# Local attention: masking by a 0/1 product on VectorE in place of mask products on TensorE, with new list weights

## What was changed

The mask tile holds 1 and 0 in place of 0 and -1e30. TensorE no longer multiplies the mask. VectorE gets an operation `mk` between `ex` and `av`: on the masked columns of both heads, `min(P, 1e30) * mask`, in place in PB (256 or 512 elements a partition; the items of the first window with two masked pieces take two operations). `av` waits for `mk`. The list is told of `mk` with a duration of 0.17 or 0.24 us, the score products are told shorter, and the numbers in `urgent` are set anew. One wait is added ahead of the mean of a norm block.

```diff
-    c["c_mask2"] = np.concatenate([np.where(qq <= kk, 0.0, NEG), np.where(qq >= kk, 0.0, NEG)],
+    c["c_mask2"] = np.concatenate([np.where(qq <= kk, 1.0, 0.0), np.where(qq >= kk, 1.0, 0.0)],
...
-        ops["sc", n] = ("PE", 0.00084 * (cols + 128 * item_mask(n)[2]), new_w + ([("ex", n - 2)] if n > 1 else []))
+        ops["sc", n] = ("PE", 0.00084 * cols, new_w + ([("ex", n - 2)] if n > 1 else []))
...
-        ops["av", n] = ("PE", 0.00084 * cols, [("ex", n)] + new_p)
+        ops["mk", n] = ("DVE", 0.1 + 0.00027 * item_mask(n)[2] * 1.0 * 256, [("ex", n)])
+        ops["av", n] = ("PE", 0.00084 * cols, [("mk", n)] + new_p)
...
-    for u, kinds in ((0, ("nmV", "sq", "tbl", "rot", "lst", "lsA", "lsV", "vV")), (0.5, ("nmA",)),
-                     (1, ("sc", "nrmV", "lq", "lqd")), (1.5, ("lap",)),
-                     (2, ("ex", "bc", "bcV", "ropeP", "qkA")), (3, ("nrm", "nrmA", "rope1")), (4, ("av", "woV")),
-                     (5, ("rope2", "lqP", "lax")), (7.5, ("lapP",))):
+    for u, kinds in ((0, ("nmV", "sq", "tbl", "rot", "lsA", "lsV", "vV",)),
+                     (0.05, ("lq", "lqd",)), (0.16, ("nmA",)), (0.38, ("lax",)), (1, ("nrmV",)),
+                     (2, ("mk", "bc", "bcV", "qkA",)), (2.05, ("nrmA",)), (3, ("nrm", "rope1",)),
+                     (3.05, ("sc", "ropeP",)), (4, ("woV",)), (4.32, ("av",)), (5, ("rope2", "lqP",)),
+                     (6.35, ("ex",)), (6.85, ("lst",)), (8.92, ("lapP",)), (9.21, ("lap",))):
...
-    for i, (k, b) in enumerate((("v", 0), ("qk", 2), ("qk", 0), ("v", 2), ("qk", 1), ("v", 1), ("wo", 0),
-                                ("qk", 3), ("v", 3), ("wo", 1), ("wo", 2), ("wo", 3))):
-        urgent[k, b] = 3.1 + 0.4 * i if i < 2 else 6 + 0.1 * i
+    for k, b, u in (("v", 0, 3.1), ("qk", 2, 5.05), ("qk", 0, 6.2), ("v", 2, 6.3), ("qk", 1, 6.4), ("v", 1, 6.5),
+                    ("wo", 0, 7.06), ("qk", 3, 6.7), ("v", 3, 6.8), ("wo", 1, 6.9), ("wo", 2, 7), ("wo", 3, 7.1)):
+        urgent[k, b] = u
...
-                                     start=(q == 0), stop=False)
-                    mcol, msrc, npc = item_mask(n)
-                    for hd in range(2):
...
-                        mm = e.matmul(P1[:, o + hd * 512 + mcol:o + hd * 512 + mcol + 128 * npc],
-                                      id_bf[:, :], mv, start=False, stop=True)
+                                     start=(q == 0), stop=(q == len(parts) - 1))
...
-                    e.wait_ge(S("ex_a"), NIT * l + n + 1)
+                    e.wait_ge(S("lk_v"), NIT * l + n + 1)
...
+                elif kind == "mk":
+                    n = ev[1]
...
+                    e.wait_ge(S("ex_a"), NIT * l + n + 1)
+                    pt = vap(PB[n % 3], mcol, [(512, 2), (1, 128 * npc)])
...
+                        mk = e.scalar_tensor_tensor(out=pt, in0=pt, scalar=P_TOP,
+                                                    in1=vap(mask2, msrc, [(0, 2), (1, 128 * npc)]),
+                                                    op0=ALU.min, op1=ALU.mult)
+                    mk.then_inc(S("lk_v"), 1)
...
+                    if i:
+                        e.wait_ge(S("ld_v"), 4 * i)
```

More of the change, by code:

```diff
@@ L22 @@
 QK_SCALE = 8.0
-NEG = -1.0e30
+P_TOP = 1.0e30
 SLACK = 60.0
@@ L462, in build_program @@
     urgent = {}
-    for u, kinds in ((0, ("nmV", "sq", "tbl", "rot", "lst", "lsA", "lsV", "vV")), (0.5, ("nmA",)),
-                     (1, ("sc", "nrmV", "lq", "lqd")), (1.5, ("lap",)),
-                     (2, ("ex", "bc", "bcV", "ropeP", "qkA")), (3, ("nrm", "nrmA", "rope1")), (4, ("av", "woV")),
-                     (5, ("rope2", "lqP", "lax")), (7.5, ("lapP",))):
+    for u, kinds in ((0, ("nmV", "sq", "tbl", "rot", "lsA", "lsV", "vV",)),
+                     (0.05, ("lq", "lqd",)),
+                     (0.16, ("nmA",)),
+                     (0.38, ("lax",)),
+                     (1, ("nrmV",)),
+                     (2, ("mk", "bc", "bcV", "qkA",)),
+                     (2.05, ("nrmA",)),
+                     (3, ("nrm", "rope1",)),
+                     (3.05, ("sc", "ropeP",)),
+                     (4, ("woV",)),
+                     (4.32, ("av",)),
+                     (5, ("rope2", "lqP",)),
+                     (6.35, ("ex",)),
+                     (6.85, ("lst",)),
+                     (8.92, ("lapP",)),
+                     (9.21, ("lap",))):
         for k in kinds:
             urgent[k] = u
-    for i, (k, b) in enumerate((("v", 0), ("qk", 2), ("qk", 0), ("v", 2), ("qk", 1), ("v", 1), ("wo", 0),
-                                ("qk", 3), ("v", 3), ("wo", 1), ("wo", 2), ("wo", 3))):
-        urgent[k, b] = 3.1 + 0.4 * i if i < 2 else 6 + 0.1 * i
+    for k, b, u in (("v", 0, 3.1), ("qk", 2, 5.05), ("qk", 0, 6.2), ("v", 2, 6.3), ("qk", 1, 6.4), ("v", 1, 6.5), ("wo", 0, 7.06), ("qk", 3, 6.7), ("v", 3, 6.8), ("wo", 1, 6.9), ("wo", 2, 7), ("wo", 3, 7.1)):
+        urgent[k, b] = u
     order = {e: [] for e in ("PE", "DVE", "ACT", "POOL", "SP")}
@@ L879, in tensor_program @@
                             r0 = hd * 64
-                            e.matmul(P1[:, o + hd * 512 + col:o + hd * 512 + col + nq],
+                            mm = e.matmul(P1[:, o + hd * 512 + col:o + hd * 512 + col + nq],
                                      KF[r0:r0 + 64, p * T + kt * 128:p * T + kt * 128 + 128],
                                      QF[r0:r0 + 64, p * T + w * 512 + q0:p * T + w * 512 + q0 + nq],
-                                     start=(q == 0), stop=False)
-                    mcol, msrc, npc = item_mask(n)
-                    for hd in range(2):
[L886 to L889, removed]
-                        mm = e.matmul(P1[:, o + hd * 512 + mcol:o + hd * 512 + mcol + 128 * npc],
-                                      id_bf[:, :], mv, start=False, stop=True)
+                                     start=(q == 0), stop=(q == len(parts) - 1))
                     mm.then_inc(S("sc_pe"), 1)
@@ L1204, in vector_program @@
                                     op=ALU.mult).then_inc(S("bm_v"), 1)
+                elif kind == "mk":
+                    n = ev[1]
+                    w, p, j = items[n]
+                    mcol, msrc, npc = item_mask(n)
+                    e.wait_ge(S("ex_a"), NIT * l + n + 1)
+                    pt = vap(PB[n % 3], mcol, [(512, 2), (1, 128 * npc)])
+                    if w == 0 and npc == 2:
+                        for q in range(2):
+                            pt = vap(PB[n % 3], mcol + 128 * q, [(512, 2), (1, 128)])
+                            mk = e.scalar_tensor_tensor(out=pt, in0=pt, scalar=P_TOP,
+                                                        in1=vap(mask2, 128, [(0, 2), (1, 128)]),
+                                                        op0=ALU.min, op1=ALU.mult)
+                    else:
+                        mk = e.scalar_tensor_tensor(out=pt, in0=pt, scalar=P_TOP,
+                                                    in1=vap(mask2, msrc, [(0, 2), (1, 128 * npc)]),
+                                                    op0=ALU.min, op1=ALU.mult)
+                    mk.then_inc(S("lk_v"), 1)
                 elif kind == "nmV":
```

## The computation

```python
DEPTH, HEADS, DIM_HEAD, WINDOW = 2, 8, 64, 512
def local_attention(q, k, v):
    w = n // WINDOW
    bq = q.reshape(b, h, w, WINDOW, d) * QK_SCALE
    ...                                  # bk, bv: the window before and this one
    sim = jnp.einsum('bhwid,bhwjd->bhwij', bq, bk)
    mask = (i < j) | (i > j + WINDOW) | (j == -1)
    sim = jnp.where(mask, -jnp.finfo(sim.dtype).max, sim)
    attn = jax.nn.softmax(sim, axis=-1)
    out = jnp.einsum('bhwij,bhwjd->bhwid', attn, bv)
...
for l in range(DEPTH):
    x = _layer(x, ...)                   # qkv, l2norm, rotary, local_attention, wo, norm, w1, gelu, w2
```

## The kernel as it stood

| what | before |
|---|---|
| time of runs, median (lowest to highest) | 2240.16 us (2138.56 to 2339.34), 3 runs |
| the profiled execution's own time | 2137.94 us |
| its span, slowest of 8 cores | 2136.1 us (cores 2118.2 to 2136.1) |
| TensorE busy | 1931.1 us, 90% |
| VectorE busy | 830.5 us, 39% |
| ScalarE busy | 1033.2 us, 48% |
| GpSimd busy | 564.2 us, 26% |
| granted TensorE clock, mean of the core | 0.947 |
| exponentials of the local attention (L1436) | 144, 152.2 us busy |

### Profiler output for the unedited kernel

The page is one execution under the profiler, slowest core; times in us unless marked ns, Lnnn a source line. Parts: engine busy times, 40 slices in busy tenths (PEclk is TensorE's granted clock), DMA queues, the critical chain, the costliest instruction groups (busy, mean ns, idle before and its releaser), DMA issues.

```text
span 2136.1 us, 28954 instructions; the slowest of 8 cores (2118.2 to 2136.1 us)
## 1 busy us (share of the span) xinstructions
PE 1931.1 (90%) x9014; PEld 827.4 (39%) x9014; DVE 830.5 (39%) x1085; ACT 1033.2 (48%) x1356; POOL 564.2 (26%) x426
## 2 busy tenths in 40 slices
PE   6676789799889999999999889889999999999995
PEld 2232333234334444444444334334444444444442
DVE  2545574654765222222221473765322222222232
ACT  2344332447855158841251257675327762147770
POOL 0424544733636000000000660555200000000015
PEclk8888799889999999999999889899999999999998
DMA  9200543110214634614517210303643544465338
GB/s 215 79 12 30 97 180 109 50 31 21 41 20 70 120 53 86 116 36 79 97 33 128 55 40 21 50 1 60 118 67 65 101 82 78 79 120 117 78 90 242
DMA packets 96255, 169.11 MB, mean 79 GB/s; under 512 B 41840, under 2 KB 55280, under 8 KB 94576
## 3 DMA queue, kind: packets, MB, share of 16 engines
q0 software_dynamic: 19584, 84.94, 24.0%
q1 hardware_dynamic: 75232, 81.81, 14.0%
q10 hardware_dynamic: 1296, 0.52, 0.1%
HBM read 214.43 MB, written 29.36 MB: 114 GB/s over the span
## 4 chain that ended last, share of the span: by engine, by line
PE 70%; DVE 8%; issue 6%; ACT 5%; DMA 4%; POOL 4%; SPq 1%; DVEq 0%; ACTq 0%; POOLq 0%
PE P L945 23%; PE P L970 13%; PE P L987 6%; PE P L1004 5%; PE P L830 4%; PE P L838 3%; PE P L861 3%; PE P L909 3%; DMA x_ld<-xT 2%; PE P L880 2%; PE P L890 2%; PE P L711 2%; ACT pm L1513 1%; PE P L770 1%; PE P L735 1%
## 5 line engine op out<-in xcount | busy, mean ns | idle before, releaser
L945 PE MATMUL P<-XB,w1r 128*128 128x512 bf16 (+1 forms) x2752 | 597.6, 378 | 4.3 <-DVE mid L1269 4.1
L945 PEld LDWEIGHTS P<-XB,w1r 128*128 128x128 bf16 (+1 forms) x2752 | 268.3, 98 | 333.0 <-issue 9.8
L970 PE MATMUL P<-mid,w2r 128*128 128x512 bf16 (+1 forms) x1408 | 353.0, 379 | 0.4 <-DMA w2r<-w2h 0.4
L1513 ACT ACTIVATE pm<-P,bnd 128x1024 bf16<-128x1024 f32 (+1 forms) x320 | 305.2, 985 | 96.8 <-PE P L987 92.9
L1496 ACT ACTIVATE glu<-P,pcol 128x512 bf16<-128x512 f32 (+1 forms) x176 | 119.9, 685 | 369.6 <-PE P L945 368.7
L1269 DVE SCALAR_TENSOR_TENSOR mid<-P,pcol,glu 128x512 bf16<-128x512 f32 (+1 forms) x176 | 131.6, 750 | 402.4 <-ACT glu L1496 402.4
L970 PEld LDWEIGHTS P<-mid,w2r 128*128 128x128 bf16 (+1 forms) x1408 | 132.9, 97 | 172.9 <-issue 31.0
L1436 ACT ACTIVATE PB<-P,bnd 128x1024 bf16<-128x1024 f32 x144 | 152.2, 1088 | 67.7 <-PE P L909 34.1
L987 PE MATMUL P<-qh,kh 96*128 96x512 bf16 (+3 forms) x640 | 170.7, 347 | 6.7 <-ACT pm L1513 6.2
L1004 PE MATMUL P<-pm,vh 128*128 128x512 bf16 (+3 forms) x640 | 169.7, 346 | 3.7 <-DVE pm L1289 3.5
L1643 POOL DMA_DIRECT2D w1r<-w1h x80 | 43.0, 538 | 439.1 <-PE P L945 431.0
(11 more groups left out here) (156 smaller groups left out, 2277.4 us busy)
## 6 DMA issues: line engine op xcount, KB each, us to landing
w1r<-w1h POOLq DMA_DIRECT2D x88, 512.0 KB, 6.3
w2r<-w2h POOLq DMA_DIRECT2D x32, 704.0 KB, 8.8
x_ld<-xT SPq DMA_DIRECT2D x32, 256.0 KB, 6.2
out<-o_st SPq DMA_DIRECT2D x32, 256.0 KB, 5.4
y<-xT SPq DMA_DIRECT2D x3, 2048.0 KB, 15.0
QW<-wqkvh POOLq DMA_DIRECT2D x6, 1024.0 KB, 15.1
v_scratch<-vst SPq DMA_DIRECT2D x4, 1024.0 KB, 5.9
kc_scratch<-cst SPq DMA_DIRECT2D x8, 512.0 KB, 3.6
```

Source lines behind the costliest of these rows:

```text
L945: mm = e.matmul(bank(2 * (i % 3) + q)[0:mw, :], wb[:, k * 256 + q * 128:k * 256 + q * 128 + mw], xbc(k, tb * 512, 512), start=(k == 0), st ...
L970: mm = e.matmul(bank(6 + j % 2), W2R[ch % 2][0:kp, k * 128:k * 128 + 128], mid[0:kp, k * 1024 + blk * 512:k * 1024 + blk * 512 + 512], sta ...
L1513: e.activation(out=pm[i % 3][:, lo:hi], in_=P1[:, (i % 2) * 1024 + lo:(i % 2) * 1024 + hi], func=AF.Exp, bias=bnd[:, 20:21], scale=MLA_SCA ...
```

## Expected

The prediction took TensorE as the busiest engine, 45 to 48 of every 50 us. Removing 30 us and adding 10 gave 20 us less than 2138: 2118 us, range 2085 to 2155 us.

## Measured

Slower: a run takes 3.2% more time than it did.

| what | before | after |
|---|---|---|
| lowest time | 2138.56 us | 2207.11 us |
| ratio, 95% interval | 1 | 1.0321 [1.026, 1.0382] |
| the profiled execution's own time | 2137.94 us | 2208.25 us |
| its span, slowest core | 2136.1 us | 2206.4 us |
| TensorE busy | 1931.1 us | 1937.6 us |

The change makes the kernel 3.2% slower, some 69 us. The first gated product is the start of the feed-forward part, so it marks the end of the stretch of the local attention.

A forecast was written before the change was run, and what follows sets the result against it.

The forecast's parts named there:

- Removed: 30 us for two layers: Local attention on TensorE: dropping the mask products saves 15 us a layer, their 7.5% of a 200 us chain of waits.
- Added: 39 us a layer on VectorE, which has room, 5 us of it charged.: VectorE products between exponentials and value product: 39 us a layer, mostly hidden; 5 us charged for the last, busy window.
- Three score buffers and the projections that the list can slip in hide the rest.: Local attention: beyond the 5 us charged a layer, the added VectorE work was claimed to cost no time.
- The new weights at nothing: Ordering of the local attention: new list numbers only move work within the same stretch, counted at nothing.
- The way to the other side, 2194 us: Rival: value products placed too early, VectorE waits behind rope products, 0.6 us for 144 items, 86 us; slower: chance 0.1.

## Afterwards

### Why the prediction was wrong

The main cause of the slowdown: the mask product on VectorE reads two tensors in SBUF, the exponentials and the mask, and when it starts while GpSimd runs one of its own products, it stands still until GpSimd is done. 256 elements take 0.42 us alone and 4.28 us when they start inside a rotary product of GpSimd. When the product was replaced by a maximum over the same columns, which is as long (0.41 and 0.68 us) but reads one tensor, no instance took over 0.689 us, and the kernel ran at 1.0114 [1.0074, 1.0155] of before in place of 1.0321 [1.026, 1.0382]. Writing is not what blocks: a product of 4 elements was held for up to 4.02 us, and a memset of the same 4 always took 62 ns. The Trainium skill states the rule of the two inputs on the page SBUF — State Buffer, section Who interferes with whom: a VectorE instruction with two SBUF inputs contends with a GpSimd instruction that reads SBUF, and one with at most one SBUF input, outside the modes that use both ports, does not. The trace agrees on both, with 4.28 and 0.41 us.

The four ratios, each step multiplied by 2138 us, add up to the whole loss of 69 us. TensorE's wait for the step on VectorE, summed over the span, goes the same way: 20.8 us for the memset of 62 ns, 27.5 us for the maximum, 50.7 us for the product.

| step | ratio to before | share |
|---|---|---|
| mask products taken from TensorE, nothing else | 0.997 [0.9959, 0.9982] | -6 us |
| the new order with its one added wait, and a step of 62 ns on VectorE between exponentials and values | 1.0055 [1.0024, 1.0085] | +18 us |
| that step as long as the product, with one SBUF operand | 1.0114 [1.0074, 1.0155] | +13 us |
| that step as the product, with two SBUF operands | 1.0321 [1.026, 1.0382] | +44 us |

The last step is clear of the noise. The +13 us is not: its two intervals overlap, so it may be a few us or twice as much.

Point by point:

- "Removed: 30 us for two layers", from the 7.5% that the mask products held on the chain of waits of a 200 us stretch. Wrong by a factor of five. The kernel before without its mask products ran at 0.997 [0.9959, 0.9982], 6 us faster. A share of the chain of waits says which work held it, not what comes off when that work goes: ScalarE's exponentials took 6.3% of the same chain, and time without a visible wait rose from 7.9 to 12.8%. With the mask products put back on TensorE beside the VectorE ones, the time stayed as it was, 2207.86 us in a single run against 2207.11 us.
- "Added: 39 us a layer on VectorE, which has room, 5 us of it charged." The work itself was priced nearly rightly, 41 us a layer without blocking, though in part by luck: the means that I divided held blocking already (undisturbed, 2048 elements take 2.34 us), and short products cost more an element. It cost about 13 us for both layers, against 10 charged. The step that failed is the one from the rows to the price, and with it the overlap: I took the rotary products' mean (2652 and 2958 ns) as the speed of the operation, let free time on VectorE hide the rest, and put waiting behind GpSimd at nothing without a reason. The same form and size went from 2341 to 5618 ns in the kernel before (min/median/max below), and all nine of the 16 that took over 2353 ns started inside a product of GpSimd: the blocking was in plain sight. So the product's mean came to 1.0 us, and the term that I left out, 44 us, is the largest of all.

```profile
L1185 DVE SCALAR_TENSOR_TENSOR KF<-raw_k,pcol,tbl x8: 2341/3346/5618, 368.2 to 1336.2; 128x2048 bf16<-128x2048 bf16 x8
L1185 DVE SCALAR_TENSOR_TENSOR QF<-raw_q,pcol,tbl x8: 2341/3196/5315, 383.6 to 1354.6; 128x2048 bf16<-128x2048 bf16 x8
```

- "Three score buffers and the projections that the list can slip in hide the rest." There are two halves for scores and three tiles for exponentials, and they did not hide it: TensorE waited 50.7 us for masked exponentials, where it had waited 0.4 us for exponentials before.
- "The new weights at nothing", that is the new numbers that order the list. With the old list numbers the change took 2222.28 us, 1.0403 [1.0374, 1.0431] of before: the new ones do no harm beside the old. The new order and the added step together cost 18 us, even when the step lasts 62 ns and is never blocked. Which of the two it is was not tried; that TensorE waited 20.8 us for this short step points to the step, but does not show it.
- The way to the other side, 2194 us, had the mask product wait its turn on VectorE behind VectorE's own rotary products. It named the right operation, and its time came near by luck, for the mechanism was another: the products were held by GpSimd, inside the instruction. I gave it 0.1.

Blocking and work are not simply additive. A product cut to 4 elements, so that almost only the blocking is left, ran at 1.0139, 18 us above the unblocked short step; the unblocked long step costs 13 us; both together cost 57 us. The small products were not blocked for less time, 34 us in layer 0 against 36 us for the full ones, yet TensorE waited 33.4 us for them and 50.7 us for the full ones. So the same blocking cost more where VectorE had more to do. Why was not isolated.

TensorE's clock is not the main cause. The slowest core had a granted clock of 0.78 in the layer 0 stretch after, 0.89 before (means over stretches at 1.2 and 2.4 GHz), while it did fewer matmuls with longer waits between them. With the mask products put back the clock was 0.85 and the time the same. The clock may still have a part in the loss of the slowest core: within one run of the change the six cores at 0.84 and 0.85 reached the end of that stretch at 637 to 643 us and the two at 0.78 at 653 and 655 us, where all eight had been at 603 to 614 us before. Whether the clock or the waits held these two back was not separated.

### What to carry to other kernels

When work is moved to VectorE, look first at how many SBUF tensors the instruction reads and at what GpSimd does in that stretch, and price it by the spread of a like instruction, not by its mean. Here two instructions of one form and size that took 2341 and 5618 ns were the sign of a blocking that no list of waits showed, since it counts as busy time. And the share of a line on the chain of waits is no price of its removal: here 30 us by the chain brought 6 us. Take the line out and time that first.

### What the runs showed of the hardware

- The blocked instruction waits for the whole operation of GpSimd, whatever its own size: a product of 4 elements took 0.163 us at the median and 4.02 us at most. Held products of 4, 256, 512 and 2048 elements ended 0.02, 0.28, 0.55 and 2.15 us after the GpSimd operation, so that most of their own work comes behind it.
- It goes both ways: GpSimd's rotary product of 2048 elements took 4.05 us at its shortest and 6.10 us when it started inside a rotary product of VectorE, in the kernel before.
- A VectorE product of 512 elements with one tensor in SBUF and one in PSUM took 673 to 690 ns in all 64 instances, 30 of them started inside a GpSimd product.
- A product of three operands on bf16 in SBUF, two of them tensors, went from 0.42 us for 256 elements to 0.684 us for 512, which is 264 ns for 256 elements more, about one nanosecond each, and 0.163 us for 4.
- A maximum over 256 or 512 bf16 elements (0.404 and 0.689 us at the extremes) costs VectorE the same time as that product, and a memset of 4 elements 62 ns; neither was ever held up by GpSimd, in 144 and 136 instances, of which 48 and 51 started inside a GpSimd product.
